# A state-space layer and a routed MLP on one core: a shorter routing chain, b2 inside the product, smaller first groups

## The diff under test

Groups are 1, 1, 2, 2 and 2 sequences instead of four of 2, so 15, 15, 23, 23 and 23 tiles. The routing has fewer links, keeps its operands in a PSUM bank `route_ps` that one of the two `hid_ps` gives up, and GpSimd no longer waits for its steps. The first 60 tiles get b2 by a bf16 product of ones with three bf16 parts of b2, prepared on GpSimd at the start; bias_mix and its copies go. The scheduler ranks by urgency less the remaining path, with new urgencies. Semaphores of the moments are signalled per part. The core of the diff:

```diff
-GROUPS = (2, 2, 2, 2)
+GROUPS = (1, 1, 2, 2, 2)
-SUMMED = 2
+LATE = 60
-NHID = 2
+NHID = 1
-TOP_LINKS, SECOND_LINKS, START_LINKS, SLOT_LINKS = 8, 6, 9, 4
+TOP_LINKS, SECOND_LINKS, START_LINKS, SLOT_LINKS = 7, 7, 8, 2
...
-PAIR_READS = ("gx", "softmax", "second", "starts", "slots", "y_shift")
+PAIR_READS = ("gx",)
...
 def two_banks(m):
-    return STORES[m][0] >= SUMMED
+    return STORES[m][1] >= LATE
...
-    rank = {key: (urgency, k) for k, (key, (urgency, _)) in enumerate(todo.items())}
+    path = remaining(todo, opens, next_of)
+    rank = {key: (urgency - path[key], k) for k, (key, (urgency, _)) in enumerate(todo.items())}
...
+        route_ps = bank("route_ps")
+        r_exp, r_cmp, r_pos = (route_ps[:, KM * E * i:KM * E * (i + 1)] for i in range(3))
...
+            nc.gpsimd.memset(b2_h[:], 0.0)
+            part = hs[0:PARTS, NH - 1, 0:E * D]
+            kept = ch[0:PARTS, NCH - 1, 0:E * D].bitcast(BF16)[:, 0:E * D]
+            pool.wait_ge(s["b2_spread"], 16)
+            link = chain(pool, s["b2_part"], 7, 0)
+            link(nc.gpsimd.tensor_copy(kept, b2_rep[0:PARTS]))
+            link(nc.gpsimd.tensor_copy(b2_h[0:1], kept[0:1]))
+            link(nc.gpsimd.tensor_tensor(part, b2_rep[0:PARTS], kept, ALU.subtract))
+            link(nc.gpsimd.tensor_copy(kept, part))
+            link(nc.gpsimd.tensor_copy(b2_h[BLOCK:BLOCK + 1], kept[BLOCK:BLOCK + 1]))
+            link(nc.gpsimd.tensor_tensor(part, part, kept, ALU.subtract))
+            link(nc.gpsimd.tensor_copy(kept, part))
+            nc.gpsimd.tensor_copy(b2_h[2 * BLOCK:2 * BLOCK + 1], kept[2 * BLOCK:2 * BLOCK + 1]).then_inc(s["b2_parts"], 1)
+            pool.wait_ge(s["b2_parts"], 1)
             walk(dict(dt_add=dt_add, weigh=weigh, scatter=scatter, gather=gather, tile_send=tile_send))
...
             def scan(n, h):
...
+                if i == 2 * (NH - 1):
+                    dve.wait_ge(s["b2_parts"], 1)
...
             def slots(g, _):
...
-                nc.vector.tensor_copy(weight[:, :, k0:k0 + kk], best[:, :, 0:kk])
-                for c in range(TOPK):
-                    last = nc.vector.tensor_tensor(pos_h[:, c, 0:kk], hot[:, c, 0:kk], pos_e[:, 0:kk], ALU.mult)
-                link(last)
-                link(nc.vector.tensor_reduce(pos_f[:, :, 0:kk], pos_h[:, :, 0:kk], AX.X, ALU.add))
-                nc.vector.tensor_copy(pos[:, :, k0:k0 + kk], pos_f[:, :, 0:kk])
+                nc.vector.tensor_tensor(pos_h[:, :, 0:kk], hot[:, :, 0:kk],
+                                        by_token(r_pos, kk)[:, None, :, :].to_broadcast([P, TOPK, kk, E]), ALU.mult).then_inc(done, 1)
+                nc.vector.tensor_tensor(past[:, 0:nt], iota_j[:, 0:nt], end_ps[0:1, None, 0:E - 1].to_broadcast([1, nt, E - 1]),
+                                        ALU.is_ge).then_inc(done, 1)
...
             def tile_down(q, _):
...
+                early = not two_banks(m)
+                if early:
+                    if q == 0:
+                        pe.wait_ge(s["b2_parts"], 1)
+                    nc.tensor.matmul(out_bank(m)[:, j * D:(j + 1) * D], ones_h[0:PARTS], b2_h[:, bass.ds(e * D, D)], start=True, stop=False)
                 for c in range(HC):
...
```

More of the change, by code:

```diff
@@ L50 @@
 NOWHERE = 1e6
+PARTS = 65
+BLOCK = 32
 TM = max(TILES)
 SETS = 2
-SUMMED = 2
+ALONE = 60
+LATE = 60
 NX2 = 4
@@ L102 @@
 }
+COST_EARLY = {"tile_down": 1.02}
 LANDING = 2.4
@@ L106 @@
 HOP = 0.18
[L107 to L132, removed]
@@ L146, with cost_of, two_banks @@
 ENGINE = {kind: engine for engine, kinds in ON.items() for kind in kinds.split()}
+def cost_of(kind, i):
+    return COST_EARLY[kind] if i < LATE and kind in COST_EARLY else COST[kind]
+def two_banks(m):
+    return STORES[m][1] >= LATE
 def keep_of(m):
-    return "tile_sum" if STORES[m][0] >= SUMMED else "tile_keep"
-def two_banks(m):
-    return STORES[m][0] >= SUMMED
+    return "tile_sum" if two_banks(m) else "tile_keep"
 FIRST_LATE = min(m for m in range(len(STORES)) if two_banks(m))
@@ L305 @@
 MISC_USE = {"turn": "channels", "states": "rows", "delta": "softplus", "turn_u": "skip_copy", "gate_turn": "gate_copy",
-            "gate_logits": "gate_bias", "count": "starts", "weigh_turn": "weigh_copy", "bias_mix": "bias_copy", "tile_turn": "tile_copy"}
+            "gate_logits": "gate_bias", "count": "starts", "tile_turn": "tile_copy"}
 def order():
[L311 to L316, removed]
+    return planned(ALONE), ALONE
 def paced(steps):
@@ L335, in pairs_ended, with remaining @@
     return ends
+def remaining(todo, opens, next_of):
+    left = {key: len(opens.get(key, ())) + (key in next_of) for key in todo}
+    before = {}
+    for a, keys in opens.items():
+        for key in keys:
+            before.setdefault(key, []).append(a)
+    for a, b in next_of.items():
+        before.setdefault(b, []).append(a)
+    path = {key: cost_of(key[0], key[1]) for key in todo}
+    ends = [key for key in todo if not left[key]]
+    while ends:
+        key = ends.pop()
+        for a in before.get(key, ()):
+            lag = MOVES[a[0]] + LANDING if a[0] in MOVES else HOP
+            path[a] = max(path[a], (cost_of(a[0], a[1]) + lag) + path[key])
+            left[a] -= 1
+            if not left[a]:
+                ends.append(a)
+    return path
 def planned(alone):
@@ L455, in program @@
         ones = sb("ones", [P, P])
-        before = sb("before", [P, P])
+        ones_h = sb("ones_h", [P, P], BF16)
+        before = sb("before", [P, P], BF16)
         iota_i = sb("iota_i", [P, KM * E], I32)
@@ L601, in after, with tile_kept @@
                 eng.wait_ge(sem, n)
+        def tile_kept(eng, m):
+            if two_banks(m):
+                eng.wait_ge(s["tile_summed"], m - FIRST_LATE + 1)
+            else:
+                eng.wait_ge(s["tile_kept"], m + 1)
         def chain(eng, sem, per, index):
@@ L758, in _ @@
             sp.dma_start(b2_rep[:], b2.rearrange("e d -> (e d)")[None, :].to_broadcast([P, E * D])).then_inc(s["b2_spread"], 16)
-            for dst, src in ((gate[:], gate_w), (b2_f[:], b2), (gate_bias[:], gate_b[None, :].to_broadcast([P, E]))):
+            for dst, src in ((gate[:], gate_w), (gate_bias[:], gate_b[None, :].to_broadcast([P, E]))):
                 sp.dma_start(dst, src).then_inc(s["small"], 16)
@@ L848, in _ @@
             nc.gpsimd.memset(ident[:], 0.0)
-            nc.gpsimd.memset(before[:], 1.0)
+            nc.gpsimd.memset(before[:], -1.0)
             nc.gpsimd.iota(iota_i[:], pattern=[[0, KM], [1, E]], base=0, channel_multiplier=0)
@@ L984, in gate_exp @@
                 act.wait_ge(s["route_max"], b + 1)
[L985 to L986 removed]
                 at = K * (b - FIRST[GROUP_OF[b]])
[L988 to L989 removed]
+                for k in range(at, at + K):
+                    last = nc.scalar.activation(r_exp[:, E * k:E * (k + 1)], r_cmp[:, E * k:E * (k + 1)], ACT.Exp, bias=r_neg[:, k:k + 1])
                 last.then_inc(s["route_exp"], 1)
[L992 to L1000 removed]
             def tile_copy(m, _):
@@ L1120, in gate_bias_ @@
+                moments(lambda k: x1[:, K * b + k, :], st_1, mv_1, s["x1_stats"], s["x1_mom"], b + 1, s["x1_ready"])
             def gate_bias_(b, _):
                 if b == 0:
-                    dve.wait_ge(s["small"], 16 * 3)
+                    dve.wait_ge(s["small"], 16 * 2)
+                g = GROUP_OF[b]
                 dve.wait_ge(s["logits_ps"], b + 1)
-                after(dve, s["route_exp"], b)
-                nc.vector.tensor_tensor(logit[:], misc[:, 0:K * E].rearrange("p (k e) -> p k e", k=K),
+                after(dve, s["routed"], g)
@@ L1142, in softmax @@
             def softmax(g, _):
                 kk = K * GROUPS[g]
-                link = chain(dve, s["top_chain"], TOP_LINKS, g)
+                k0 = K * FIRST[g]
+                a, c = by_token(r_exp, kk), by_token(r_cmp, kk)
+                done = s["top_chain"]
                 dve.wait_ge(s["route_exp"], LAST[g] + 1)
-                link(nc.vector.tensor_reduce(r_sum[:, 0:kk], r_exp[:, 0:kk], AX.X, ALU.add))
-                link(nc.vector.reciprocal(r_sum[:, 0:kk], r_sum[:, 0:kk]))
@@ new lines, in second @@
+                a, c = by_token(r_exp, kk), by_token(r_cmp, kk)
+                done = s["second_chain"]
+                dve.wait_ge(s["top_chain"], TOP_LINKS * (g + 1))
+                nc.vector.scalar_tensor_tensor(out=a, in0=hot[:, 0, 0:kk], scalar=-2.0, in1=a, op0=ALU.mult,
+                                               op1=ALU.add).then_inc(done, 1)
+                dve.wait_ge(done, SECOND_LINKS * g + 1)
+                nc.vector.tensor_reduce(best[:, 0:kk], a, AX.X, ALU.max).then_inc(done, 1)
@@ L1167, in starts @@
+                dve.wait_ge(done, SECOND_LINKS * g + 5)
+                nc.vector.tensor_reduce(pick[:, 0:kk], c, AX.X, ALU.min).then_inc(done, 1)
+                dve.wait_ge(done, SECOND_LINKS * g + 6)
+                if g:
+                    dve.wait_ge(s["prefix_ready"], g)
```

(51 more changed lines are left out.)

243 lines of the change are left out of this document (100 added, 143 removed).

## The program it belongs to

```python
def layer(x, W_dt, b_dt, W_B, W_C, D_param, A_log, gamma, beta):   # x: 8 sequences x 512 tokens x 128
    xn = layernorm(x) * gamma + beta
    dt = softplus(xn @ W_dt.T + b_dt)
    B_in, C_in = xn @ W_B.T, xn @ W_C.T                 # 16 states
    # for each state n, along the 512 tokens:  h = exp(dt * A) * h + dt * B_in * xn
    return sum_n(C_in * h) + D_param * x

def mlp(x, gate_w, gate_b, w1, b1, w2, b2):             # 8 experts, hidden 512, top 2
    p = softmax(x @ gate_w + gate_b)
    v, e = top_k(p, 2)
    out = relu(x @ w1[e] + b1[e]) @ w2[e] + b2[e]
    return sum_k(v * out)

x = x + layernorm(layer(layernorm(x), ...))
x = x + layernorm(mlp(layernorm(x), ...))
```

## The kernel as it stood

| what | value |
|---|---|
| time, median of 3 runs | 448.86 us (448.4, 448.86, 450.94) |
| span of the profiled execution | 448.2 us |
| TensorE busy | 391.6 us (87%) |
| VectorE busy | 346.0 us (77%) |
| ScalarE busy | 322.6 us (72%) |
| GpSimd busy | 296.8 us (66%) |
| filler products on TensorE | 78.6 us into `y_ps`, 28.2 us into `out_ps` |
| DMA | 123.08 MB, mean 275 GB/s |

### Its profile

How to read it: one execution, slowest core, us unless ns; L and a number is a source line. 1 busy time by engine, 2 the same in 40 slices (tenths; PEclk the granted TensorE clock), 3 DMA queues, 4 the chain that set the end, 5 groups by cost and what they waited for, 6 DMA issues and landing times.

```text
span 448.2 us, 10054 instructions
## 1 busy us (share of the span) xinstructions
PE 391.6 (87%) x2798; PEld 311.2 (69%) x2820; DVE 346.0 (77%) x865; ACT 322.6 (72%) x880; POOL 296.8 (66%) x220
## 2 busy tenths in 40 slices
PE   6199989999999999999999899899999896999700
PEld 2045646456556547997897799899999885999700
DVE  5999899999999999989999489997347543341245
ACT  3867477685279479899999899987785774857413
POOL 3067647565499997448999329999777676777720
PEclk9679999999999999999999999999999996999955
DMA  7799999999496997999999999985887697867241
GB/s 201 256 419 305 389 405 351 322 330 326 156 294 251 323 324 249 407 335 285 343 368 362 310 288 312 402 273 154 226 253 207 186 269 199 232 189 228 64 140 47
DMA packets 66740, 123.08 MB, mean 275 GB/s; under 512 B 7816, under 2 KB 38800, under 8 KB 62336
## 3 DMA queue, kind: packets, MB, share of 16 engines
q1 hardware_dynamic: 61648, 113.55, 76.8%
q0 software_dynamic: 4320, 8.89, 6.4%
q10 hardware_dynamic: 720, 0.01, 0.1%
HBM read 106.51 MB, written 15.92 MB: 273 GB/s over the span
## 4 chain that ended last, share of the span: by engine, by line
PE 30%; DVE 20%; DMA 10%; issue 10%; POOL 5%; ACT 3%; DVEq 1%; SPq 1%; POOLq 0%; ACTq 0%
PE hid_ps L1452 8%; PE out_ps L1466 7%; DVE hs L1102 6%; DVE u_ps L1093 5%; DMA xt<-slots_in 3%; PE y_ps L1368 3%; DMA slots_in<-x,pos 3%; PE y_ps L1466 3%; PE u_ps L1452 2%; DMA w_tile<-w_rows 2%; POOL slots_in L821 2%; PE misc L1422 2%; PE y_ps L1428 1%; POOL ch L801 1%; ACT hid_t L1014 1%
## 5 line engine op out<-in xcount | busy, mean ns | idle before, releaser
L801 POOL TENSOR_TENSOR ch<-hs,c_rep 128x1024 f32<-128x1024 f32 x64 | 151.2, 2365 | 81.7 <-DVE hs L1102 21.1
L1102 DVE TENSOR_TENSOR_SCAN hs<-ab,u_ps 128x512 f32<-128x512 f32 x128 | 150.0, 1204 | 1.6 <-ACT ab L940 1.5
L940 ACT ACTIVATE ab<-dt,decay 128x512 f32<-128x512 f32 x128 | 89.0, 722 | 29.0 <-DVE hs L1102 28.1
L1093 DVE TENSOR_TENSOR u_ps<-b_rep,gx_ps 128x512 f32<-128x512 f32 x128 | 81.4, 679 | 3.6 <-DMA b_rep<-rows_dram 3.6
L1014 ACT ACTIVATE hid_t<-hid_ps,w_tile 128x128 f32<-128x128 f32 x252 | 71.2, 377 | 15.0 <-PE hid_ps L1452 9.8
L1428 PE MATMUL y_ps<-none 128*128 128x512 bf16 x324 | 78.6, 379 | 1.3 <-issue 0.5
L821 POOL DMA_INDIRECT slots_in<-x,pos x64 | 64.0, 1000 | 22.1 <-issue 13.2
L1466 PE MATMUL out_ps<-w_f,hid_t 128*128 x544 | 72.6, 277 | 2.0 <-ACT ot L1023 1.2
L1452 PE MATMUL hid_ps<-xt_t,w_tile 128*128 128x128 f32 x504 | 68.3, 279 | 1.4 <-ACT xt_t L1007 0.7
L1466 PEld LDWEIGHTS out_ps<-w_f,hid_t 128*128 128x128 f32 x544 | 66.3, 192 | 4.0 <-issue 3.6
L1368 PE MATMUL y_ps<-ident,ch 128*128 128x128 f32 x512 | 66.6, 274 | 2.0 <-POOL ch L801 1.1
(11 more groups left out here) (145 smaller groups left out, 470.3 us busy)
## 6 DMA issues: line engine op xcount, KB each, us to landing
b_rep<-rows_dram SPq DMA_DIRECT2D x64, 512.0 KB, 6.9
c_rep<-rows_dram SPq DMA_DIRECT2D x32, 1024.0 KB, 8.2
w_tile<-w_rows SPq DMA_DIRECT2D x92, 258.0 KB, 3.9
xt<-slots_in SPq DMA_DIRECT2D x20, 258.0 KB
slots_out<-ot SPq DMA_DIRECT2D x33, 128.0 KB
slots_in<-w_f SPq DMA_DIRECT2D x2, 1483.5 KB, 13.3
x<-x SPq DMA_DIRECT2D x8, 256.0 KB, 5.9
out<-mix SPq DMA_DIRECT2D x8, 256.0 KB, 4.3
```

The costliest lines, as they stand in the source:

```text
L801: nc.gpsimd.tensor_tensor(ch[:, n % NCH], hs[:, n % NH], c_rep[:, r // 2, 2 * (r % 2):2 * (r % 2) + 2].rearrange("p n t -> p (n t)"), ALU. ...
L940: nc.scalar.activation(ab[:, i % NA], dt[:, b % 2], ACT.Exp, scale=decay[:, 2 * r + h:2 * r + h + 1]).then_inc(s["decayed"], 1)
L1093: nc.vector.tensor_tensor(u_ps[i % NU][:], b_rep[:, n % NBR, h], gx_ps[:], ALU.mult).then_inc(s["driven"], 1)
L1102: nc.vector.tensor_tensor_scan(hs[:, n % NH, h * T:(h + 1) * T], ab[:, i % NA], u_ps[i % NU][:], 0.0, ALU.mult, ALU.add).then_inc(s["scann ...
```

## Expected

VectorE's scans were taken to bound the kernel until the last sum over states, then GpSimd's 87 row transfers. Gains of 3 us behind the scans and 5 us before gave 8 us less, 441 us, 8 times in 10 between 430 and 451.

## Timing with the edit

Change in run time: +0.55%.

The changed kernel takes 450.65 us (median of 13 runs, 450.12 to 452.97), the kernel before, measured beside it, 448.4 us (13 runs, 446.89 to 450.94). The ratio is 1.0055, with an interval of 1.0034 to 1.0076: a little slower. The profiled execution has a span of 448.8 us and a time of 450.58 us, beside a span of 448.2 us before. All times are of executions in the chip's fast state; only the kernel with a quarter of the gathers left out also ran in a slower one, in two of its ten executions, the profiled one among them.

What follows compares the result with a forecast made beforehand.

Steps and rivals of the forecast that it cites:

- half of VectorE's idle time from 240 us on comes back, and a little elsewhere, 5 us: Before the scans' end: VectorE idles 8.2 of the 30 us from 240; about half, plus a little elsewhere, recovered: 5 us.
- GpSimd's 87 transfers set the tail, with 3 us of slack to gain: Behind the scans: 87 unchanged transfers at 1.27 us make 110 of 113 us, so a smaller tile backlog gains at most 3.
- VectorE's work up to the last product was to be about equal: Before the scans end: shorter routing per group, but run four times instead of three, leaves VectorE's work about equal.
- The routing was to be shorter, 8 to 6 us: Routing of each group: some 6 us instead of 8, by its number of links.
- tiles begin earlier: TensorE before the scans' end: 99 tiles instead of 92, but begun a sequence earlier, where TensorE runs fillers.
- The other side that was named: At the head: GpSimd's b2 split delays the third pair's scan 12 us or more; 6 us stalling gives 455 us.

Runs made afterwards that it cites:

- the second profile of the changed kernel: The changed kernel run once more, unaltered, as a control: 452.5 us, ratio 1.0057 to the kernel before.

## Afterwards

### Why the prediction was wrong

The prediction was 441 us with a range of 430 to 451, and 0.70 for faster. The time, 450.65 us, stands at the very edge of that range (1.0055 times the 448.86 us of before is 451.3), 9.7 us above the forecast, and on the other side of the time before. Both terms of the forecast gain, 5 us before the scans' end and 3 us behind it, came out at nothing.

**The main cause.** In the stretch from 236 us to the scans' end the engines had less work, and all of the saving went into new waits; the one that experiments isolate is that of a 0.21 us copy of token ids which the new order put too early into ScalarE's queue. It waits 3.30 us for a scatter's rows to land, although its ids are wanted only some 105 us later, and holds back B, C and dt of a coming sequence and the decays behind them: TensorE then idles 3.90 us, GpSimd 6.31, and VectorE 5.38; of the last two about 4.2 and 2.1 us come from the copy. With these id copies alone moved back the kernel took 447.55 us, 0.9975 of the kernel before, in place of 1.0055: that is the whole difference between slower and level with the kernel before. Moved the other way, so that the copy waited 6.72 us, the kernel took 455.93 us. The traces show 1.35 to 1.7 us of the first gain in the stretch up to the last product, and 3.3 us of the second loss. So the copy accounts for 3.1 to 3.6 us of the 9.7; without it the kernel is still 6.5 us above the forecast, since the gain did not come, and why is shown only in part. The Trainium skill, "PSUM — Partial Sum Buffer", "Engine vs sequencer instructions", calls the queues of ScalarE, VectorE and GpSimd strict FIFO; the trace agrees, with B's copy starting at 241.89 us and the decays at 242.37, behind the id copy at 241.78.

**The step that failed first: "half of VectorE's idle time from 240 us on comes back, and a little elsewhere, 5 us".** From 240 to 270 us VectorE got 1.3 us back; from 270 to 300 us it lost 5.0. From 236 us to GpSimd's last product by C (the multiplication of the scanned states by C, which ends the scans' stretch) VectorE had 4.0 us less to do and was idle 17.0 us, where it had been idle 12.9. The last product ended at 314.07 us, for 313.85 before: 5 us forecast, none measured. The prediction read the idle time as VectorE's own reserve. It was the end of chains across four engines with fixed orders: the wait of GpSimd for the routing, 15.55 us, went, and four others of 16.75 us in sum came. What sets the last product beyond the id copy stays open: with the id copies later and the routing of sequences 4 and 5 made to end 4.4 us earlier, it still ended at 315.61 us and the kernel took 452.0 us, and with the steps that begin the last sequence's sums moved forward too it ended at 315.09 us and the kernel took 458.69 us. That a fixed order hands each gain to the next wait is argued from these two, not shown.

**The step "GpSimd's 87 transfers set the tail, with 3 us of slack to gain".** The 87 row transfers (gathers, scatters and sends by indirect DMA) are there, at 1.27 us each, and the row stretch from the first gather's start to the last send's end is as long as before, 114.5 us for 114.3. But with 12 gathers, 15 us, left out the kernel came down 2.6 us, and with an estimated 14 us less of TensorE's tiles it stood at 450.2 us. So GpSimd is not the limit alone: without the gathers it waited 2.86 us for TensorE's tiles ahead of the last group's scatters, with fewer tiles its gathers kept the scatters at 347.29 us, for 347.43. The program itself ties the two, as it holds each transfer until a planned number of tiles is out; what cutting both would give was not measured. In the changed kernel the tail runs from the last product (314.07 us) over the logits of the last sequence (333.3, VectorE having waited 8.69 us for TensorE, which was at tiles; 328.9 before), the counts (341.6, 4.50 us of waiting) and the end of the routing (344.5; 342.3 before) to sixteen scatters and the first tile of the last group at 375.40 us; in the kernel before that tile was transposed from 373.50 us on. The gain of 3 us was none: from the last product to the end it is 134.7 us for 134.4.

**What held.** VectorE's work up to the last product was to be about equal: 208.23 and 61.02 us in the two stretches, for 208.84 and 65.06. The routing was to be shorter, 8 to 6 us: the steps behind the exponent take about 5.5 us in the last group, for 7.95. The reason given, the number of links, does not carry this: the links in the diff fall only from 27 to 24, which would be 7 us. And tiles begin earlier, but the backlog is no smaller: by 300 us 48 of 99 tiles have passed the first layer, 41.5 of 92 before, which leaves 51 and 50.5. The seven tiles more have eaten the earlier start.

**The other side that was named,** a stall at the head by GpSimd's split of b2 into three parts, does exist, 1.85 us at the first scan, and shows no price: without the split the kernel took 451.35 us. The kernel did end slower, but through another mechanism, a wait that the new order brought and that no term of the sum stood for.

### What to carry to other kernels

Idle time of the busiest engine is only to be had if the chain that ends it gets shorter: follow that chain through every engine before giving it a number. In a kernel whose orders are fixed by a scheduler, look for cheap instructions that wait for a transfer and stand in front of the next stage's work, and place them late; the cost is the wait and not the instruction. And where leaving out one engine's work gives little, see which wait stands right behind it before calling that engine no limit. A scheduler that places an instruction at the moment it reckons a transfer to land leaves no room for a longer landing, and an in-order queue then stalls everything behind it.

### What was not expected of the hardware

- A scatter's landing varies much. From the start of the last scatter of the fourth sequence to the release of the id copy it was 241.78 - 235.21 = 6.6 us in the changed kernel, and 239.40 - 237.03 = 2.4 us where the copy came 8 us earlier in the order. In the second profile of the changed kernel it was 247.63 - 240.72 = 6.9 us. The scheduler's table reckons with 4.0 us (1.27 for the issue, 0.3 and 2.4 behind it). What makes the difference is not shown.
- Short VectorE operations stretch beside a product on GpSimd. VectorE's timeline of the changed kernel, with the drive's product of dt and x at the head and with a shift of eight integers in the routing, and then that shift in the kernel with the id copies later and the routing of sequences 4 and 5 earlier:

```profile
17.09 2.50 DVE L1067 TENSOR_TENSOR gx_ps<-dt,xa 128x512 f32<-128x512 f32 x1
...
267.60 0.37 DVE L1184 TENSOR_SCALAR til_i<-cnt_i 128x8 int32<-128x8 int32 x1
```

```profile
261.47 2.10 DVE L1190 TENSOR_SCALAR til_i<-cnt_i 128x8 int32<-128x8 int32 x1
```

  The first takes 0.70 us in the kernel before, where GpSimd stood idle then, and 2.50 us beside the b2 split. The shift takes 0.17 us as a rule, and 2.10 us beside the product that runs from 261.19 to 263.55 us, at whose end it comes free; the routing's other operations, with an operand in PSUM, stay at 0.22 us beside such a product. The Trainium skill, "SBUF — State Buffer", "Who interferes with whom", says that VectorE contends with GpSimd's reads when both its inputs are in SBUF, that its modes with two ports contend as well, and that one SBUF input outside those modes doesn't; the trace agrees with the first by 2.50 for 0.70 us and with the last by the 0.22 us, and the shift, which has one input, would have to be of the second kind, which no run here shows.
- A wait on ScalarE costs some of TensorE's clock as well. TensorE's timeline of the changed kernel, and of the kernel before, at the sums over two pairs of states that follow the product for dt:

```profile
245.96 2.97 PE L1367 MATMUL y_ps<-ident,ch 128*128 128x128 f32 x16
```

```profile
242.98 1.91 PE L1368 MATMUL y_ps<-ident,ch 128*128 128x128 f32 x16
```

  In the changed kernel TensorE had idled 3.90 us; from 242.5 to 248 us its granted clock was 0.50, the lower level of 1.2 GHz, and the product for dt took 2.07 us for 1.13. From 248 to 254 us the clock was 0.99 again. In the kernel before, where TensorE had idled 0.68 us there, it was 1.00 throughout from 236 to 270 us.
